# Second paired attention started inside the experts' last batch, with its first twelve score units ahead of the stage, and a reordered start of the local attention

## The diff under test

The experts' tail now begins behind the gate of their fourth batch (`gate3`, 3), eight hidden units earlier, and the paired attention's preparation (projections, splits, stores, first four fetches) runs beside the units from there to the third batch's transposes. Its plan then holds score units 0 to 11 and the transposes of its first row maxima ahead of all other units. Score units 0 to 9 run interleaved with the experts' last hidden and outward units, all ten in a new fourth slot (banks 6 and 7); for that the experts' outward units of the last batch take turns in banks 4 and 5 alone. Score units 10 and 11 run between the experts' last statistics, their application and the last transposes. The ten dummy matmuls at turned unit 0 go. In the local stage the fifth block's squares and sum move behind the first block's scaling and transposes, the first query transposes have 8 dummy matmuls instead of 20, and GpSimd's addition of the bias b2 is a step of its own, placed with the layer norm instead of with `four`.

```diff
@@ Core, Paired
-        self.lent, self.left, self.met = [], [], 0
+        self.lent, self.left, self.met, self.sixth = {2: [], 3: []}, [], 0, None
...
-              2: {("turned", 0): 10, ("turnx", 2): 6, ("turnx", 3): 6}}
+              2: {("turnx", 2): 6, ("turnx", 3): 6}}
...
         if kind == 2:
-            self.head = self.plan.index(("scores", 0))
+            self.head = self.plan.index(("scores", 11)) + 1
+            self.meet = tuple((self.plan.index(("scores", n)), at) for n, at in zip((0, 10, 11), C.met))
+            self.sixth = C.sixth
...
-            C.lent.append((S["v_lin"], 0, 0))
+            C.lent[2].append((S["v_lin"], 0, 0))
+            C.lent[3].append((S["v_scores"], 9))
...
-        self.slots = Turns(self.plan, 3, {"scores": S["v_scores"], "turned": S["s_turned"]})
+        self.slots = Turns(self.plan, 4, {"scores": S["v_scores"], "turned": S["s_turned"]},
+                           lambda step: (3,) if kind == 2 and step[0] == "scores" and step[1] < 10 else range(3))
...
         plan += first + [("fetch", k) for k in range(4)]
+        ahead = [("scores", t) for t in range(5)] + [("rows", 0)] + [("scores", t) for t in range(5, 12)] if self.kind else []
+        plan += ahead
...
-            if t < N:
+            if t < N and ("scores", t) not in ahead:
                 plan.append(("scores", t))
...
-            if 5 < t < N + 5 and t % 5 == 2:
+            if 5 < t < N + 5 and t % 5 == 2 and ("rows", t // 5 - 1) not in ahead:
                 plan.append(("rows", t // 5 - 1))
...
             fill(e, C, C.bank[2 * s], filled)
+            if self.kind == 2 and key[0] == 0:
+                for x in self.sixth:
+                    w.wait_ge(*x)
+                w.wait_ge(S["v_lin"], 0, 0)
+            if self.kind == 2 and key[0] == 5:
+                w.wait_ge(S["s_rows"], 0)
             w.wait_ge(S["y_fetch", k % 5], k)
@@ Local
-    FILLED = {("lin", 0, 0): 11, ("v", 0): 11, ("turnq", 0): 20, ("turnq", 8): 8, ("fill", 27): 10, ("fill", 31): 14, ("ot", 30): 8,
+    FILLED = {("lin", 0, 0): 11, ("v", 0): 11, ("turnq", 0): 8, ("turnq", 8): 8, ("fill", 27): 10, ("fill", 31): 14, ("ot", 30): 8,
...
-        for n in range(5):
+        for n in range(4):
             shift(n)
             plan.extend([("lin", n, 0), ("lin", n, 1), ("square", n, 0), ("square", n, 1)])
             summed(n)
-            if n == 3:
-                plan.extend([("v", 0), ("even", 0), ("v", 1), ("even", 1)])
-        plan.extend([("scale", 0), ("turnq", 0), ("turnk", 0)])
+        plan.extend([("v", 0), ("even", 0), ("v", 1), ("even", 1), ("lin", 4, 0), ("lin", 4, 1), ("scale", 0), ("turnq", 0), ("turnk", 0),
+                     ("square", 4, 0), ("square", 4, 1), ("sum", 4)])
...
-                work += [(at, L, [("roll", L)]), (at + 2, L, [("ln", L)]), (at + 4, L, [("two", L)]),
+                work += [(at, L, [("roll", L)]), (at + 2, L, [("ln", L), ("base", L)]), (at + 4, L, [("two", L)]),
...
-            w.wait_ge(S["g_four"], L)
+            w.wait_ge(S["g_base"], L)
@@ Experts
-        self.tail = len(self.plan) - 1 - self.plan.index(("turnx", 2))
-        self.past = (("s_turnx", 2),)
+        late = self.plan.index(("gate3", 3)) + 1
+        self.tail = len(self.plan) - late
+        self.past = (("v_gate1", 3),)
+        C.met = [self.plan.index(x) + 1 - late for x in (("turnx", 2), ("ln", 3), ("fin", 3))]
...
+        C.sixth = [(S["v_outward"], 21), (S["s_turnx"], 2)]
...
+    def sums(self, m):
+
+        return self.C.bank[4 + (m % 8 % 3 if m < 24 else m % 2)]
...
-            by, gg = C.bank[4 + ex % 3], self.GG[m % 2]
+            by, gg = self.sums(m), self.GG[m % 2]
             w.wait_ge(S["v_hidden"], 2 * m + 1)
-            w.wait_ge(S["v_outward"], m - 3 if ex >= 3 else m - 2 - ex)
+            w.wait_ge(S["v_outward"], m - 3 if ex >= 3 and m < 24 else m - 2)
@@ sequence
-        for at, to in zip(((0, 0), s.meet), (s.meet, (len(head), len(tail)))):
+        for at, to in zip(((0, 0), *s.meet), (*s.meet, (len(head), len(tail)))):
```

More of the change, by code:

```diff
@@ L398 @@
     head, tail, past, sent = 0, NB - 1, None, ("pad",)
-    meet = (0, 0)
+    meet = ()
     def __init__(self, C):
@@ L942, in __init__ @@
         self.head = self.plan.index(("fetch", 3))
-        self.meet = (self.plan.index(("scores", 0)), C.met)
+        self.meet = ((self.plan.index(("scores", 0)), C.met),)
         self.parts = {
@@ L1501, in __init__ @@
                   "hg": 1, "five": 1, "fin": 2, "turnx": 1},
-            "g": {"init": 1, "tabs": 1, "sum": 1, "scale": 1, "four": 1},
+            "g": {"init": 1, "tabs": 1, "sum": 1, "scale": 1, "base": 1},
         }
@@ L1897, in on_gpsimd @@
             e.tensor_tensor(k3, k3, self.SM[n // 4 % 3][:, n % 4, 16:32].unsqueeze(2).broadcast_to((128, 16, 64)), ALU.mult).then_inc(S["g_scale"].sem, 1)
-        elif kind == "four":
+        elif kind == "base":
             x3 = self.X1[:, n % NB, :].rearrange("p (q c) -> p q c", q=4)
@@ L1901, in on_gpsimd @@
             w.wait_ge(S["y_roll"], n)
-            e.tensor_tensor(x3, x3, W["b2" + str(n // NB)].unsqueeze(1).broadcast_to((128, 4, 128)), ALU.add).then_inc(S["g_four"].sem, 1)
+            e.tensor_tensor(x3, x3, W["b2" + str(n // NB)].unsqueeze(1).broadcast_to((128, 4, 128)), ALU.add).then_inc(S["g_base"].sem, 1)
     def on_sync(self, e, w, step):
@@ L2030, in on_tensor @@
             w.wait_ge(*self.seven.freed(*step))
+            for s in C.lent.get(b, ()):
+                w.wait_ge(*s)
             if b == NB - 1:
@@ L2033, in on_tensor @@
             w.wait_ge(S["v_fin"], b)
-            if b == NB - 1:
-                for s in C.lent:
-                    w.wait_ge(*s)
             turn_tensor(e, C, b, C.bank[7]).then_inc(S["t_turnx"].sem, 1)
@@ L2082, in on_vector @@
             b, ex = m // 8, m % 8
-            by, we, y = C.bank[4 + ex % 3], self.WE[b % 2], C.YB[:, b % 2, :]
+            by, we, y = self.sums(m), self.WE[b % 2], C.YB[:, b % 2, :]
             src = y if ex else C.XK[:, b, :]
```

## What the kernel has to compute

```python
# layer 4: mixture of experts, E = 8, top K = 2, hidden H = 256
x = _layernorm(x + sum over the two chosen e of gate[e] * (silu(x @ W1[e].T) * (x @ W2[e].T)) @ W3[e].T)
# layer 5: attention, 16 heads of 8, ALiBi bias, causal
att = softmax(q @ k.T / sqrt(8) + slopes[h] * -|i - j|, causal)
x = _layernorm(x + (att @ v) @ Wo + bo)
# layer 2: local attention, 2 layers, 8 heads of 64, window 64
q, k = l2norm(q) * q_scale, l2norm(k) * k_scale    # then rotary positions
x = x + attention(q, k, v) @ wo
x = x + (a * gelu(g)) @ w2 + b2
```

## Where the time went without the edit

| | before |
|---|---|
| time, median of 3 runs (lowest to highest) | 2208.58 us (2207.82 to 2211.89) |
| the profiled execution's own time | 2208.14 us |
| its span | 2206.4 us |
| PE (TensorE) busy | 1989.3 us, 90% |
| DVE (VectorE) busy | 1457.9 us, 66% |
| ACT (ScalarE) busy | 1105.7 us, 50% |
| POOL (GpSimd) busy | 819.8 us, 37% |
| mean granted TensorE clock | 0.978 of full speed |
| chain that ended last | PE 36%, DVE 6%, ACT 5%, issue 3%, DMA 2% |

### Profiler output for the unedited kernel

One profiled execution on the slowest core, in us unless ns is written; L12 is line 12 of the kernel. 1 busy time (PEld: TensorE's weight loads), 2 busy tenths in 40 slices (PEclk: granted clock), 3 DMA queues, 4 the chain that ended last, 5 costly groups with the idle time before them and its releaser, 6 DMA issues.

```text
span 2206.4 us, 44963 instructions
## 1 busy us (share of the span) xinstructions
PE 1989.3 (90%) x17759; PEld 1178.1 (53%) x17759; DVE 1457.9 (66%) x2871; ACT 1105.7 (50%) x1932; POOL 819.8 (37%) x1161
## 2 busy tenths in 40 slices
PE   7888789999878999998998899999799999999889
PEld 3343566666644454554665444445455666666446
DVE  5775688878778777773655785121677676767474
ACT  2665356555513444555322466222576675757433
POOL 3654434333127748442001421000535345453033
PEclk8999999999999999999999999999999999999999
DMA  3430111111234434210202320000565564656152
GB/s 123 143 116 2 30 30 30 27 33 26 76 101 131 136 90 141 77 34 20 87 1 64 98 82 11 33 0 1 166 207 176 181 207 140 210 165 186 52 116 59
DMA packets 184425, 199.15 MB, mean 90 GB/s; under 512 B 55970, under 2 KB 153046, under 8 KB 179734
## 3 DMA queue, kind: packets, MB, share of 16 engines
q1 hardware_dynamic: 184214, 196.27, 30.0%
HBM read 93.53 MB, written 92.08 MB: 84 GB/s over the span
## 4 chain that ended last, share of the span: by engine, by line
PE 36%; DVE 6%; ACT 5%; issue 3%; DMA 2%; POOL 1%; SPq 1%; DVEq 0%; ACTq 0%; POOLq 0%
PE PS L2184 5%; PE PS L373 4%; PE PS L2440 3%; PE PS L2456 3%; PE PS L2428 3%; ACT AR L2603 3%; PE PS L2025 3%; PE PS L2012 3%; PE PS L2015 2%; PE PS L648 1%; PE PS L2815 1%; PE PS L2796 1%; PE PS L2794 1%; DVE AR L2521 1%; DMA AR<-ZD 1%
## 5 line engine op out<-in xcount | busy, mean ns | idle before, releaser
L1334 ACT ACTIVATE AR<-PS 128x1024 f32<-128x1024 f32 x160 | 162.4, 1023 | 122.7 <-PE PS L1085 121.7
L770 ACT ACTIVATE AR<-PS 128x1024 f32<-128x1024 f32 x160 | 162.5, 1023 | 92.3 <-PE PS L579 45.2
L1189 DVE TENSOR_REDUCE AR<-PS 128x2 f32<-128x768 f32 (+1 forms) x192 | 160.0, 865 | 45.5 <-PE PS L1064 22.9
L2603 ACT ACTIVATE AR<-PS,AR 128x512 f32<-128x512 f32 x256 | 173.7, 686 | 30.3 <-DVE AR L2521 29.7
L2659 POOL TENSOR_TENSOR RA<-AR,RA 128x288 f32<-128x288 f32 x128 | 88.0, 697 | 270.2 <-DVE RA L2532 139.6
L2521 DVE TENSOR_REDUCE AR<-PS 128x2 f32<-128x1024 f32 x128 | 156.8, 1225 | 13.6 <-DVE PS L2518 0.9
L2428 PE MATMUL PS<-AR 64*128 64x200 f32 (+2 forms) x1280 | 145.1, 350 | 2.5 <-ACT AR L2603 1.8
L1892 POOL TENSOR_TENSOR AR<-AR 128x1024 f32<-128x1024 f32 x32 | 75.5, 2358 | 172.7 <-DVE AR L1745 172.7
L2440 PEld LDWEIGHTS PS<-CC,AR 64*128 64x128 f32 x2048 | 77.5, 140 | 95.2 <-issue 76.6
L2440 PE MATMUL PS<-CC,AR 64*128 64x64 f32 x2048 | 91.9, 229 | 35.5 <-ACT AR L2587 14.1
L2428 PEld LDWEIGHTS PS<-AR 64*128 64x128 f32 x1280 | 109.9, 191 | 5.4 <-ACT AR L2603 2.2
(11 more groups left out here) (368 smaller groups left out, 5002.3 us busy)
## 6 DMA issues: line engine op xcount, KB each, us to landing
ZD<-RC SPq DMA_DIRECT2D x32, 1152.0 KB
AR<-ZD SPq DMA_DIRECT2D x32, 640.0 KB
ZP<-AR SPq DMA_DIRECT2D x128, 160.0 KB, 2.5
SP<-AR SPq DMA_DIRECT2D x40, 384.0 KB, 2.6
AR<-SP SPq DMA_DIRECT2D x128, 96.0 KB
RA<-SP SPq DMA_DIRECT2D x32, 384.0 KB
SP<-AR SPq DMA_DIRECT2D x40, 256.0 KB, 2.9
RC<-RC SPq DMA_DIRECT2D x64, 130.0 KB
```

The source lines that it names most:

```text
L770: e.activation(self.PT[m % 6], C.PS[:, 2 * s:2 * s + 2, :], ACT.Exp).then_inc(S["s_turned"].sem, 1)
L1189: i = e.tensor_reduce(nm[:, :, 4 * up + q:4 * up + q + 1], src[:, :, a:a + wd], AX, ALU.max, negate=True)
L1334: e.activation(self.PT[m % 6], C.PS[:, 2 * s:2 * s + 2, :], ACT.Exp).then_inc(S["s_turned"].sem, 1)
L2603: i = e.activation(self.PP[n % 5][:, hh, 16:528], C.bank[2 * (n % 2) + hh], ACT.Exp, bias=self.NMX[n % 4][:, hh:hh + 1], accum_out=self.DE ...
```

## Expected

TensorE was taken as full in the experts' last units but not the bound for 16.8 us behind them. Seam 4.3, local start 4.3 and bias additions 1 sum to 9.6 us less: 2199 us, range 2191 to 2206.

## Measured

About level: a run takes 0.36% less time than it did.

The changed kernel takes 2202.37 us, median of 20 runs (2194.46 to 2212.63). The kernel before, in 20 runs beside them, takes 2210.88 us (2206.02 to 2217.15). The ratio is 0.9964 with a 95% interval of 0.9954 to 0.9974, which is 8 to 8.5 us less (the ratio, and the difference of the medians). The forecast was 2199 us, 9.6 us less.

What follows compares the result with a forecast made beforehand.

Steps and rivals of the forecast that it cites:

- the seam: From the experts to the second paired attention: 11.8 us saved, less 7.5 us price, gives 4.3 us.
- the local start: Local stage: scale 0 ahead and twelve dummy matmuls fewer start the first query transposes at about 227.2, gaining 4.3 us.
- each of the twelve: Behind the experts' last transposes: twelve score fills, each waiting for VectorE's maximum of an earlier one.
- The saving behind the transposes: Behind the experts' last transposes: about 5 us remain instead of 16.8, saving 11.8 us.
- The price ahead of them: Ahead of the experts' last transposes: ten fills moved to where TensorE is full, costing 7.5 us in all.
- ten fills: Among the experts' last units: each fill takes 0.50 us at full clock, 5 us for ten.
- fill 0's wait: Among the experts' last units: fill 0 waits for ScalarE's copy of the third batch, 1 us.
- the one slot that ten units share: Among the experts' last units: sharing a single slot costs the ten fills 1.5 us.
- The feared case: At the seam: TensorE waits about 1.5 us at each fill, 15 us in all, ending at 2212; slower given 0.08.
- The normalisation: At the experts' end: fills 10 and 11 fit into it at no cost.
- the b2 addition: Local stage: placing GpSimd's bias additions earlier gains 1 us, a guess.
- The second batch's chain: Second paired attention: the split chain keeps its distance from turned unit 0; its stall neither grows nor vanishes.

Runs made afterwards that it cites:

- the seam's part alone: The change at the experts-to-second-paired-attention seam, with the local stage of the kernel before: 2202.84 us, ratio 0.9967 against the kernel before.
- the local part alone: Kernel before plus the local stage's changes (scale 0 ahead, 8 dummy matmuls instead of 20, earlier b2 addition), old seam: 2205.19 us, ratio 0.9982.

## Looking back

### Why the prediction was right, and which terms of it were not

The kernel was forecast at 2199 us, 9.6 us less than before, and measured 2202.37 us, 8 us less (ratio 0.9964, interval 0.9954 to 0.9974). The direction and the two places were right. One term had the wrong sign, and others cancelled, so that the total came so close is in part luck: the three distances that the traces show, 4.5 us gained at the seam, 4.7 at the local start and 3.1 lost behind it, add up to 6.1 us, which the interval of the measured gain (5.7 to 10.2 us) holds as well.

**The main cause.** Two stretches in which TensorE was held up by order and not by work have been closed. First, the twelve score units of the second paired attention no longer stand alone behind the experts. There VectorE needed about 14 us for their row maxima, about 1.2 us each, and TensorE went at that pace: the first three fills found free slots, and five of the others waited 0.24 to 0.48 us, not each of the twelve as the prediction has it. Now nine of the maxima run beside the experts' units, where VectorE had time to spare (4.76 us busy of 8 before the change), and three in the normalisation. The way from the experts' last transposes to turned unit 0, the new stage's first unit behind its score units, fell from 17.43 to 5.23 us, for 7.7 us more ahead of it, net 4.5 us in the trace of the change and 6.0 with the seam's part alone. The seam's part alone measured 2202.84 us, ratio 0.9967 (0.9954 to 0.9980). Second, at the start of the local attention GpSimd's first scaling no longer waits behind a later block's sum, and twelve dummy matmuls fewer stand ahead of the first query transposes: the local part alone measured 2205.19 us, ratio 0.9982 (0.9971 to 0.9994). The two ratios multiply to 0.9949, and the whole change measured 0.9964 and again 0.9961 (0.9946 to 0.9976); the intervals are too wide to say whether the parts add up exactly.

**The seam: 4.3 us forecast, 4.5 found.** A fill is TensorE's work on one score unit. The saving behind the transposes was put at 11.8 us and was 12.2. The price ahead of them was put at 7.5 us: 5 for ten fills, 1 for fill 0's wait, 1.5 for the one slot that ten units share. It was 7.7 (5.3, 0.8, nothing, 1.0 and 0.6), in other parts:
- Nine fills cost 5.3 us, about 0.59 each, and not 0.50. A fill itself takes what was forecast (1179.74 to 1180.25, 0.51 us at full clock), but the experts' matmuls around it lose some 0.1 us more: they start 1.39 us apart with a fill of four masks between them (1178.79 to 1180.18) and the next 0.96 (1180.18 to 1181.14), where without a fill it is 0.86 (1177.93 to 1178.79).
- Fill 0 waited 1.51 us, and the last to come was the first fetch from DRAM, not ScalarE's copy. But TensorE had waited 0.69 us for that copy at this place before the change too, so the added price is 0.8 us. With the seam's part alone fill 0 waited 0.69 us, for the copy. So the preparation, which starts eight hidden units earlier, is ready just in time or 0.8 us late.
- The single slot costs nothing that shows: fills 1 to 9 have no wait of their own. The feared case, 1.5 us at each fill and a time of 2212, did not come, and the trace shows why: one or two of the experts' units, 1.7 to 1.8 us each on TensorE, lie between two fills, and VectorE's maximum of 1.22 us fits into that.
- The normalisation was called free, and this term of the sum was put at nothing wrongly. It grew by 1.0 us, from 7.03 us (last outward unit at 1199.42, transposes at 1206.45) to 8.03 (1205.92 to 1213.95). Score units 10 and 11 are indeed free: VectorE takes the maximum of unit 10 (1211.57) while it would wait for the normalisation's scale factors, and that of unit 11 behind it. But the tenth fill, unit 9, comes behind the last outward unit, and its maximum stands in VectorE's queue ahead of the statistics and takes 1.22 us there.
- The stretch ahead of the third batch's transposes grew by 2.2 us, but 1.7 of it are two projections of 0.86 us that stood behind them before (1172.37 and 1183.67) and now stand ahead (1146.29 and 1155.81): moved within the price and not added to it. The other 0.5 us and 0.1 for the transposes of the first maxima are added.

That the score units and not the early preparation gain was settled by running the preparation early and the score units late: 2207.26 us, ratio 0.9996 (0.9982 to 1.0009).

**The local start: 4.3 us forecast, 4.7 found.** The first query transposes were expected at 227.2 us and start at 226.91 instead of 231.57. GpSimd's scale 0, the scaling of the first block, had its input at 220.81 us before and at 220.89 after, and it ran at 229.62 behind the fifth block's sum and at 221.15 ahead of it. The page "PSUM — Partial Sum Buffer" of the Trainium skill, in its section on engine and sequencer instructions, says that the queues of ScalarE, VectorE and GpSimd are strictly first in, first out; the trace agrees. The earlier scaling is only part of the gain. Before the change the transposes waited 2.01 us for GpSimd behind twenty dummy matmuls, which ran until 229.57; now they start with no wait behind eight, which began at nearly the same time (225.18 against 225.09). So, as an estimate from these rows, the new order with twenty dummy matmuls would have gained 2.0 us, and the twelve fewer give the other 2.7; no run has one without the other.

How much of this reaches the end, no single trace tells. In the trace of the change 3.6 us of it are left at the last local score unit (587.74 against 591.37) and 0.2 at the experts' second transposes (1124.08 against 1124.28), most of it lost to the b2 addition below. That this part is faster to the end is shown by the times of the local part alone, 0.9971 to 0.9994.

**The b2 addition: 1 us of gain forecast, 3 us of loss found.** This is the step that failed. GpSimd's addition of the bias b2 placed earlier was put at 1 us of gain, a guess without a row behind it. Moved alone it measured 2211.86 us, ratio 1.0004 (0.9992 to 1.0016), and the way from the last local score unit to the shifted attention's first transposes was 221.3 to 221.5 us in all four traces that have it and 218.2 to 218.6 in all four that do not. The whole change with only this step put back measured 2198.16 us beside 2202.11 for the whole change, but with intervals that overlap, so the 3 us are shown by the distances and not by the times.

How it costs is read from the traces and was not isolated. The gain that was hoped for is there: VectorE no longer waits for the addition (6.3 us in two waits before, none after), and the way from the last local score unit to the local stage's last transposes is 41.2 us instead of 43.2. Behind them 4.9 us are lost. One part shows in VectorE's own rows: an application of four instructions takes 3.40 us in all four traces with the early addition, while GpSimd works beside it nearly from start to end, and 1.95 us in all four without it, where GpSimd works beside the first two thirds. After the change, then before it:

```profile
625.52 3.40 DVE L347 TENSOR_SCALAR AR<-AR 128x128 f32<-128x128 f32 x4 [0.51 <-ACT AR L361]
```

```profile
632.53 1.95 DVE L347 TENSOR_SCALAR AR<-AR 128x128 f32<-128x128 f32 x4 [0.51 <-ACT AR L361]
```

Then TensorE waits 2.89 us for VectorE, and the granted clock of the 60 us around is 0.85 instead of 0.94:

```profile
628.98 0.66 PE L1712 MATMUL PS<-CC,AR 128*128 128x128 f32 x4 [0.73 <-DVE AR L347]
...
633.20 1.35 PE L1051 MATMUL PS<-XT,RA 128*128 128x512 f32 x2 [2.89 <-DVE AR L1168]
634.34 1.92 PE L1718 MATMUL PS<-AR,RA 128*128 128x512 f32 x2
```

The two matmuls of the last line take 1.92 us; the same two at full clock, in the kernel before, take 1.10.

**The second batch's chain.** The stores and fetches of the next batch's split queries and keys were forecast to keep their distance from turned unit 0. Turned unit 0 to the end of TensorE's wait for the fifth fetch was 15.32 us (1223.88 to 1239.20) and is 16.16 (1219.18 to 1235.34), and TensorE's wait in it was 2.3 us and is 2.8. So it was nearly as forecast, 0.5 us longer: the wait has neither gone nor grown by what was saved ahead of it.

### What to carry to other kernels

Work that is moved from a stretch where TensorE waits into a stretch where it is full costs its full price there; the gain is what the waiting stretch loses less that price, here 12.2 less 7.7 us. When an instruction stands behind both a late input and dummy matmuls, both have to go: by these rows fewer dummy matmuls alone would have gained nothing and the new order alone 2.0 of 4.7 us. Interleaved steps sit in every engine's queue, also where they cost nothing on TensorE: look for what stands ahead of the chain that ends the stage (here one maximum ahead of the statistics). An addition moved earlier on an idle engine is not free of risk: here it won 2 us at its own place and lost 4.9 behind it, so measure each such step by itself before it rides along with a good one.

### What the runs showed of the hardware

The time of one execution follows the mean clock that TensorE was granted in it. Of the unchanged kernel's executions one took 2201.74 us at a granted clock of 0.978 and another 2215.72 us at 0.970. Of the changed kernel's executions, one took 2194.46 us at 0.979 and another 2212.63 us at 0.971. A fit over the 119 executions of seven kernels that have both numbers gives 1.5 us per 0.001 of mean clock, with a scatter of 1.8 us around it. At equal clock by this fit the seam's part alone is 2.8 us faster than the kernel before (plus or minus 1.8), the local part alone 5.4 (1.3), the moved b2 addition alone 0.5 us slower (1.3), and the change with b2 put back 0.2 us slower than the change (1.9). So the times of the seam alone (7.3 us by the medians) and of b2 put back (4.0) owe much to the clock of those few executions. Whether an edit brought the lower or higher clock or chance did, the times do not show.

A change of 0.2 to 0.4% is smaller than this, so it needs many runs, or a distance between two points of the trace that holds still: the way from the last local score unit to the shifted attention was repeatable to 0.4 us inside each group while the executions' spans were up to 20.7 us apart (2199.5 and 2220.2 us).

The granted clock shows two levels. From 636.10 to 637.30 us of the changed kernel it is 0.50, and the two matmuls of 128x512 that start at 634.34 take 1.71 us to the next start; the same two at 599.54, at full clock, take 0.86. The Trainium skill's page "TensorE: Matmul & The Clock Gate", in its section "What's actually happening", puts the two levels at 1.2 and 2.4 GHz. The trace agrees: one is twice the other. Here the low level came behind the 2.89 us in which TensorE waited; behind another wait, of 3.47 us ahead of 618.79, the same trace has 1.00, so a wait of about this length was not followed by it each time. Before the change the score fills behind the experts, between TensorE's waits for VectorE, ran at 0.50 from 1207.80 to 1220.00 us; laid among the experts' units they run at 1.00.

VectorE's instructions were slower where GpSimd worked beside them: four of them of 128x128 (L347) took 3.40 us with GpSimd busy nearly all the while, 1.95 with GpSimd busy for two thirds of it, and four of the same operation and size took 1.11 at 620.64, where GpSimd did nothing. No run separates this from other causes.
